# PSUM copies and shifts divided between ScalarE and VectorE by a table, a row flag added with the residual, and a key mask in 32-row matmuls

### What does this kernel compute?

```python
def _attention(xq, xkv, wq, wk, wv, wo, mask_bhqk):
    Q = _split_heads(xq @ wq)
    K = _split_heads(xkv @ wk)
    V = _split_heads(xkv @ wv)
    scores = jnp.einsum('bhqd,bhkd->bhqk', Q, K) / jnp.sqrt(jnp.float32(D_K))
    scores = jnp.where(mask_bhqk, scores, -jnp.inf)
    attn = jax.nn.softmax(scores, axis=-1)
    out = jnp.einsum('bhqk,bhkd->bhqd', attn, V)
    return _merge_heads(out) @ wo
...
x_mha = _attention(x, x, mha_wq, mha_wk, mha_wv, mha_wo, self_mask)       # A0
x = _layer_norm(x + x_mha, g1, b1)
x_cmha = _attention(x, encoder_output, cmha_wq, cmha_wk, cmha_wv, cmha_wo, kv_pad_mask)   # A1
x = _layer_norm(x + x_cmha, g2, b2)
x_ff = jax.nn.relu(x @ ff_w1 + ff_b1) @ ff_w2 + ff_b2                      # F0
x = _layer_norm(x + x_ff, g3, b3)
...
```

### What does the change do?

A table, SPLIT, decides for every copy out of PSUM and every shift whether VectorE or ScalarE does it, and both engines have code for every kind. Counted in the table, VectorE gets 22 of 48 shifts, 4 of 12 key copies, 2 of the 4 value copies without bias, 5 of 24 query copies, 6 of 24 o_raw, 11 of 24 o_t, 2 of 16 x_t and 2 of the 4 hidden halves of F0. The flag of a wholly masked row was added to the softmax sums of each head before the reciprocal; now the maximum over the heads gives one flag for a row, and it is added with the residual, in the same instruction. The key mask of A1, which is the same for all rows, is added through a left operand whose 32-row bands hold ones in their first row, in four matmuls of 32 rows instead of 128. The orders of all engines and the bank places are new. The filler matmuls are 12 + 3 + 4 instead of 12 + 3 + 4 + 2 + 2; the 3 stand ahead of another step.

```diff
+SPLIT = """
+00001111001000001011100001101010010010000001000100000011001000010010001110011000011000010010010111000100101000001010
+1000110000110100100001100010100110010000
+"""
+_split = iter("".join(SPLIT.split()))
+ON_VECTOR = {(lane, *beat): next(_split, "0") == "1" for lane in range(2 * B) for beat in either_lane(lane)}
...
+        def either(x, *beat):
+
+            return (by_vector if (x, *beat) in BY_VECTOR else by_scalar)[beat[0]], NTH[(x, *beat)]
...
                     for j in range(GROUPS):
-                        nc.tensor.matmul(bank((x, "S", s, j))[:], id16[:], group_mask(x, s, j),
+                        every = group_rows(j) if ATTN[s]["mask"] == "key" else slice(0, 128)
+                        left = first_rows if ATTN[s]["mask"] == "key" else id16
+                        nc.tensor.matmul(bank((x, "S", s, j))[:], left[every, :], group_mask(x, s, j)[every],
                                          start=True, stop=False, skip_group_check=True)
...
-                        pe.wait_ge(done["q_t"], nth(x, "q_t", s, c))
+                        pe.wait_ge(*either(x, "q_t", s, c))
...
+                            if s in biased:
+                                act.wait_ge(keys_biased, 2 * nth(0, "key_bias", s))
+                                for c in range(KC):
+                                    ins = nc.scalar.activation(k_eo[x, s][:, c, odd, :], src[:, c, :], ACT.Identity,
+                                                               scale=parity[:, odd:odd + 1], bias=k_bias[s][:, odd, c:c + 1])
...
+                nc.vector.memset(first_rows[:], 0.0).then_inc(rows_made, 1)
+                dve.wait_ge(rows_made, 1)
+                for j in range(GROUPS):
+                    nc.vector.memset(first_rows[32 * j:32 * j + 1, :], 1.0).then_inc(rows_made, 1)
...
                     dve.wait_ge(done["max"], max(nth(x, "max", s, j) for j in range(GROUPS)))
-                    nc.vector.tensor_scalar(nan_flag[x][:], neg_max[x][:], OVERFLOW, 0.0, ALU.mult, ALU.mult
+                    nc.vector.tensor_reduce(row_max[x][:], neg_max[x][:].rearrange("p j n -> p (j n)"), AX_X, ALU.max
+                                            ).then_inc(rows_reduced, 1)
+                    dve.wait_ge(rows_reduced, nth(x, "flag", s))
+                    nc.vector.tensor_scalar(nan_flag[x][:], row_max[x][:], OVERFLOW, 0.0, ALU.mult, ALU.mult
                                             ).then_inc(done["flag"], 1)
...
-                    total = heads[:, :, DH:DH + 1]
-                    if ATTN[s]["nan"]:
-                        dve.wait_ge(done["flag"], nth(x, "flag", s))
-                        nc.vector.tensor_tensor(sums[x][:, own].unsqueeze(2), total,
-                                                nan_flag[x][:].rearrange("p j n -> p (j n)")[:, own].unsqueeze(2), ALU.add).then_inc(sums_made, 1)
-                        dve.wait_ge(sums_made, turn(VECTOR_ORDER, (x, "o_norm", s, half), [t for t in ATTN if ATTN[t]["nan"]]))
-                        total = sums[x][:, own].unsqueeze(2)
-                    nc.vector.reciprocal(recip[x][:, own].unsqueeze(2), total).then_inc(recip_made, 1)
+                    nc.vector.reciprocal(recip[x][:, own].unsqueeze(2), heads[:, :, DH:DH + 1]).then_inc(recip_made, 1)
...
-                    nc.vector.tensor_tensor(x_sum[x][:], src[:, 0:D], residual[:], ALU.add).then_inc(done["sum"], 1)
+                    if s in ATTN and ATTN[s]["nan"]:
+                        dve.wait_ge(done["flag"], nth(x, "flag", s))
+                        nc.vector.scalar_tensor_tensor(out=x_sum[x][:], in0=src[:, 0:D], scalar=nan_flag[x][:, 0:1], in1=residual[:],
+                                                       op0=ALU.add, op1=ALU.add).then_inc(done["sum"], 1)
+                    else:
+                        nc.vector.tensor_tensor(x_sum[x][:], src[:, 0:D], residual[:], ALU.add).then_inc(done["sum"], 1)
...
```

More of the change, by code:

```diff
@@ L136, in tensor_lane, with either_lane @@
         yield from (("nT", s, 0), ("oT", s, 1), ("O", s, 0), ("nT", s, 1), ("O", s, 1))
+def either_lane(lane):
+    if lane >= B:
+        for s in CONTEXT_STAGES:
+            yield "k_eo", s
+            if not ATTN[s]["b"]:
+                yield "v", s
+        return
+    for s in STAGES:
+        yield "x_t", s
+        if s in FFN:
+            if not FFN[s]["gelu"]:
+                yield from (("h_t", s, 0), ("h_t", s, 1))
+            continue
+        yield from (("q_t", s, 0), ("q_t", s, 1))
+        if ATTN[s]["kv"] == "self":
+            yield "k_eo", s
+        yield from (("shift", s, j) for j in range(GROUPS))
+        if ATTN[s]["kv"] == "self" and not ATTN[s]["b"]:
+            yield "v", s
+        yield from (("o_raw", s, 0), ("o_raw", s, 1), ("o_t", s, 0), ("o_t", s, 1))
+SPLIT = """
[4 more added lines that the diff above has]
+ON_VECTOR = {(lane, *beat): next(_split, "0") == "1" for lane in range(2 * B) for beat in either_lane(lane)}
 def vector_lane(lane):
@@ L144, in vector_lane @@
                 yield "pairs", "in"
-            if ATTN[s]["b"]:
-                yield from (("k_eo", s), ("v", s))
+            if ON_VECTOR[lane, "k_eo", s]:
+                yield "k_eo", s
+            if ATTN[s]["b"] or ON_VECTOR[lane, "v", s]:
+                yield "v", s
         if lane == B:
@@ L149, in vector_lane, with mine @@
         return
+    def mine(*beats):
+        return [beat for beat in beats if ON_VECTOR.get((lane, *beat))]
     yield "masks", "in"
     for s in STAGES:
+        yield from mine(("x_t", s))
         if s == "A3":
             yield "floor", "in"
+        if s in FFN:
+            yield from mine(("h_t", s, 0), ("h_t", s, 1))
         if s in ATTN:
+            yield from mine(("q_t", s, 0), ("q_t", s, 1), ("k_eo", s), ("v", s))
             if ATTN[s]["kv"] == "self" and ATTN[s]["b"]:
-                yield "k_eo", s
+                yield "v", s
             for j in range(GROUPS):
@@ L160, in vector_lane @@
                 yield "max", s, j
[L161 to L165, removed]
+                yield from mine(("shift", s, j))
             if ATTN[s]["nan"]:
                 yield "flag", s
+            yield from mine(("o_raw", s, 0), ("o_raw", s, 1))
             yield from (("o_norm", s, 0), ("o_norm", s, 1))
+            yield from mine(("o_t", s, 0), ("o_t", s, 1))
         yield "sum", s
@@ L174, in scalar_lane @@
 def scalar_lane(lane):
[L176 to L193, removed]
+    own = [beat for beat in either_lane(lane) if not ON_VECTOR[(lane, *beat)]]
+    if lane < B:
+        own += [("exp", s, j) for s in ATTN for j in range(GROUPS)]
+        own += [("h_t", s, half) for s in FFN if FFN[s]["gelu"] for half in range(2)]
+        steps = ["x_t", "q_t", "k_eo", "shift", "v", "exp", "o_raw", "o_t", "h_t"]
+        own.sort(key=lambda beat: (STAGES.index(beat[1]), steps.index(beat[0])))
+    yield from own
 def pool_lane(x):
@@ L223 @@
 TENSOR = """
[L224 to L228, removed]
+00100111100110001010000000101110121104001011020010110200100211001010000130000030201020111010100020000013000013113110
@@ L229 @@
+01120013010100100100011000120100100021301020001000001000001010001010000000001030101000101003000121000114000111100001
+11000012102110113210001120101000000000101010101001003002003014111001111011101100101101101000000100001010101000010014
+13001110121012100102101100101001000100011000011000001110101000100201140000101210001011100011011011001010020100010010
+0100100100001010001000000000
 """
 VECTOR = """
-00101011040012120100010000101010101000001010100010000000203012101200010000000012101110000m00001110000000001010101020
@@ L240 @@
-0100
+00100201001011101100101110101000021001000010100100101020300011000011131000121110100100000000000030001010000020100110
+00000200001000001011120011103011102000101001001010010000000011101302111010101030010000001010100011000010121211101001
+0010020000000000100012111000110100141010111010010010000100010000001010100000
 """
 POOL = """
-10002024232220330031100021313020102000001010000010100000001010101010000010100000
+10002000210010242210002210213030213120000030101010100010001000001010000010000010
@@ L249 @@
 PLACES = """
-01234567012345670243026735426173540261750463275104367512753012715276015427635041237654027135642071354265402715361536
-21045276043527106435720431642351702617241372413743576423576423567016705423136703167023514672305164237506154601753275
-463012463051273460517324
+01234567015276431021035271304256173042561370452106527342637450213506157340157346017540672340567234056271603715465461
+04630746017436201543607214635740631047365341652341657240136572401360423157065730625746201537462015374620467210435643
+564237623501467235014673
 """
 WARM = """
-c0000000000030000000000000000000000000000000000000000000000000000000000000000000000000000000000000000000000000000000
-00000000000000000000000000000000000000000000000000400000000000000000000000000000000000000000000000002000000000000000
-00002000000000
```

(82 more changed lines are left out.)

54 lines of the change are left out of this document (23 added, 31 removed).

### Where does the old version spend its time?

The page is one execution under the profiler, slowest core; times in us unless marked ns, Lnnn a source line. Parts: engine busy times, 40 slices in busy tenths (PEclk is TensorE's granted clock), DMA queues, the critical chain, the costliest instruction groups (busy, mean ns, idle before and its releaser), DMA issues.

```text
span 185.1 us, 3928 instructions; the slowest of 8 cores (180.5 to 185.1 us)
## 1 busy us (share of the span) xinstructions
PE 164.5 (89%) x1415; PEld 124.6 (67%) x1415; DVE 114.2 (62%) x310; ACT 94.0 (51%) x278; POOL 34.4 (19%) x60
## 2 busy tenths in 40 slices
PE   8498899997989999999899998768896998987994
PEld 3294677864679898677576865456753777647983
DVE  2012936839989653669668999896626679465001
ACT  2043994449822442569435666126782248926520
POOL 3000000415718932100130001320002300014000
PEclk9879999999999999999999999995899999999999
DMA  6999999999997200000000000000000000000001
GB/s 71 224 254 270 371 355 284 234 327 298 289 358 322 85 1 0 5 0 0 5 0 5 0 0 4 0 0 0 0 5 0 0 4 0 4 0 0 4 0 57
DMA packets 4738, 17.75 MB, mean 96 GB/s; under 512 B 752, under 2 KB 2032, under 8 KB 3568
## 3 DMA queue, kind: packets, MB, share of 16 engines
q1 hardware_dynamic: 4432, 16.98, 29.2%
q10 hardware_dynamic: 288, 0.52, 1.8%
HBM read 17.24 MB, written 0.26 MB: 95 GB/s over the span
## 4 chain that ended last, share of the span: by engine, by line
PE 65%; DVE 14%; ACT 8%; issue 6%; DMA 4%; POOL 1%; SPq 0%; DVEq 0%; POOLq 0%
PE bank L682 19%; PE bank L675 16%; PE bank L668 16%; PE bank L724 6%; PE bank L715 4%; PE bank L737 4%; DMA x_hat<-in_x 4%; DVE neg_max L935 3%; ACT probs L848 2%; ACT probs L854 2%; DVE probs L941 1%; ACT weight L848 1%; DVE bn L986 1%; DVE recip L963 1%; DVE x_t L965 1%
## 5 line engine op out<-in xcount | busy, mean ns | idle before, releaser
L935 DVE TENSOR_REDUCE neg_max<-bank 128x4 f32<-128x512 f32 x40 | 25.6, 682 | 17.1 <-PE bank L724 17.1
L854 ACT ACTIVATE probs<-bank 128x512 f32<-128x512 f32 x48 | 26.8, 611 | 4.8 <-PE bank L668 4.6
L848 ACT ACTIVATE probs<-bank,neg_max 128x128 f32<-128x128 f32 x80 | 22.5, 396 | 8.2 <-DVE neg_max L935 8.2
L668 PE MATMUL bank<-id,probs 128*128 128x128 f32 x160 | 22.7, 287 | 2.7 <-ACT probs L848 2.0
L668 PEld LDWEIGHTS bank<-id,probs 128*128 128x128 f32 x160 | 18.5, 147 | 7.8 <-ACT probs L848 3.1
L682 PEld LDWEIGHTS bank<-x_t,weights_A 128*128 128x128 f32 x128 | 17.5, 211 | 3.3 <-issue 3.0
L682 PE MATMUL bank<-x_t,weights_A 128*128 128x128 f32 x128 | 18.7, 300 | 1.1 <-ACT x_t L824 1.1
L614 POOL TENSOR_TENSOR root<-var_eps,halves 128x1 f32<-128x1 f32 x10 | 5.5, 548 | 74.4 <-DVE var_eps L994 74.3
L824 ACT COPY x_t<-bank 128x256 f32<-128x256 f32 x16 | 6.0, 374 | 23.2 <-PE bank L668 23.1
L724 PE MATMUL bank<-k_eo_A,q_t 32*128 32x256 f32 x192 | 14.4, 420 | 1.3 <-ACT q_t L837 1.3
L682 PE MATMUL bank<-x_t,weights_F 128*128 128x128 f32 x128 | 15.0, 276 | 0.6 <-ACT x_t L824 0.6
(11 more groups left out here) (88 smaller groups left out, 248.3 us busy)
## 6 DMA issues: line engine op xcount, KB each, us to landing
weights_F<-in_weights_F SPq DMA_DIRECT2D x2, 2052.0 KB, 21.6
weights_A<-in_weights_A SPq DMA_DIRECT2D x4, 1026.0 KB, 19.4
weight<-in_fside SPq DMA_DIRECT2D x2, 1024.0 KB, 20.1
rows_A<-in_rows_A SPq DMA_DIRECT2D x3, 512.0 KB, 22.2
weights_A<-in_weights_A SPq DMA_DIRECT2D x1, 1024.0 KB, 9.7
rows_F<-in_rows_F SPq DMA_DIRECT2D x2, 384.0 KB, 22.0
rows_A<-in_rows_A SPq DMA_DIRECT2D x1, 768.0 KB, 26.9
weights_A<-in_weights_A ACTq DMA_DIRECT2D x2, 256.0 KB, 7.4
```

The costliest lines, as they stand in the source:

```text
L668: mm = nc.tensor.matmul(dst[:, 128 * c:128 * c + 128], src[:, 128 * c:128 * c + 128], id32[:], start=True, stop=True, is_transpose=True)
L848: ins = nc.scalar.activation(scores_at(x, s, j)[:, GH * j + n, :], src, ACT.Identity, bias=neg_max[x][:, j, n:n + 1])
L854: nc.scalar.activation(probs[x][:, slots(j), :].rearrange("p n q -> p (n q)"), bank((x, "T", s, j))[:], ACT.Exp).then_inc(done["exp"], 1)
L935: nc.vector.tensor_reduce(neg_max[x][:, j, :], src, AX_X, ALU.max, negate=True).then_inc(done["max"], 1)
```

### How long did it take before?

| what | before |
|---|---|
| time, median of 2 runs | 187.02 us (186.52 to 187.53) |
| the profiled execution's own time | 186.89 us |
| its span on the slowest core | 185.1 us |
| spans of the eight cores | 180.5 to 185.1 us |
| PE busy | 164.5 us (89%), 1415 matmuls |
| DVE busy | 114.2 us (62%), 310 instructions |
| ACT busy | 94.0 us (51%), 278 instructions |
| POOL busy | 34.4 us (19%) |
| chain that ended last | PE 65%, DVE 14%, ACT 8%, issue 6%, DMA 4%, POOL 1% |

### What was expected?

The prediction took TensorE to bound the kernel, busy for 164.5 of 185.1 us. Its terms summed as 187.0 - 1.6 (key mask) - 1.2 (flag) - 1.2 (key copies) = 183.0 us, with a range of 179.0 to 187.0 us.

### What happened to the run time?

The kernel now needs 6.5% less time.

The changed kernel takes 175.71 us (median of 11 runs) against 187.36 us of the kernel before (10 runs): a ratio of 0.935, with a 95% interval of 0.930 to 0.941. It is faster by some 12 us, three times what was forecast, and lies outside the range.

The account below looks back on a forecast made before the run.

Parts of the forecast that it names:

- the sum: Whole kernel: 187.0 less 1.6 (mask), 1.2 (flag) and 1.2 (key copies) makes 183.0 us; no term for the new orders.
- The key mask: On TensorE, eight 128-row mask matmuls cut to 32 rows: 2.1 us to about 0.5, saving 1.6 us.
- The flag off the path: Between transpose and normalisation, the flag addition goes: 0.20 us each for 6 of 16 halves, 1.2 us saved.
- Key copies to ScalarE: From 110 to 130 us, eight of twelve key copies on ScalarE, against four before: 1.2 of VectorE's 1.65 us saved.
- The way to a slower time: New orders and fewer fillers open two more low-clock gaps, 2.8 us each; flag and key-copy savings vanish; near 191 us.

### Why was the prediction wrong?

The prediction was 183.0 us, with 179 to 187; the kernel took 175.7. The direction was right, on two operations that are worth about what the sum gave them (3 to 4 us), and the size a third of the truth. The main cause of the outcome is the new order of the steps on the engines: the kernel before, with the same instructions on the same engines and only reordered (and 11 fillers fewer), took 176.15 us, 0.9425 of before, where the whole change took 0.935.

- **The sum gave the new orders nothing.** This is the step that failed. The prediction took TensorE to wait for little in most stretches, looked for its waits from 110 to 130 us, and named the orders only as a way to lose. But TensorE was idle for 20.6 us in all, and the order made part of that: with the kernel before only reordered, the idle time fell to 15.3 us. In the first attention TensorE waited 1.13 us for a shift, since the scores of both items came ahead of the first row maximum (15.35 us) and filled all eight PSUM banks; in the changed kernel the scores of one item come first, the maxima begin at 13.82 us, the wait is gone, and the first product with the values begins at 20.64 us instead of 23.65, with no instruction of TensorE ahead of it made cheaper. For the whole change the sum is 5.1 us less idle time and 6.1 us less busy time. Of the busy time the key mask is 1.3 us and four fillers fewer about 1.0; that the rest shrinks with the waits, as a matmul alone takes longer than one in a row (below), is a reading that no run isolates.
- **The key mask: 1.6 us saved.** The mechanism was right and the size nearly: 2.1 us became 0.8, not 0.5, as the eight matmuls run four at a time and not 5.6. In the changed kernel the saving comes home, together with the next one. In the old orders it didn't: with the two operations alone, in the old orders, the kernel took 187.21 us (1.005 of before), and TensorE's wait for the shifts grew from 2.1 to 3.1 us.
- **The flag off the path: 1.2 us.** In the new orders it seems worth more than forecast. With both operations put back into the changed kernel, TensorE waited 3.5 us for normalised outputs instead of 0.8, the mask took 2.0 us instead of 0.8, and the cores at 0.99 to 1.00 of the clock took 3.7 us longer; added to the reordered kernel before, with an order of their own, the two gained 2.9 us. The sum had 2.8 us for both.
- **Key copies to ScalarE: 1.2 us out of the stretch from 110 to 130 us.** No run shows this gain. TensorE was busy for 15.64 of these 20 us before and for 15.58 after, though other steps fall there now; and with orders that one and the same search found, the kernel with the whole table (170.79 to 174.78 us) is not told from the one without it (171.67 to 173.87 us), which leaves room for 1.2 us either way. As the prediction said, VectorE wasn't relieved.
- **The way to a slower time, two more gaps at a low clock,** came in part and cost little: on the slowest core the granted clock was 0.83 from 120 to 130 us, where it had been 0.72, and a new stretch of 0.83 stands from 30 to 40 us, with TensorE busy for 7.68 of the ten.

What stays open: the change's own orders were made for its table, so they can't be priced apart from it. Those orders with the old engines gave 1.004 of before, and the table in the old orders 1.104. That the orders are the cause rests on the other orders, which gave 11.0 us with neither table nor operations, and on the table, which showed no gain over 3 us.

### What carries over to other kernels?

Where every engine serves a fixed list, follow each wait of the busiest engine back to the step that starts what it waits for, and ask whether that step could stand earlier, and whether the work behind the wait has its input and a place to write. Here all eight PSUM banks were full of scores, and an earlier first set of scores closed the gap. A cheaper operation ahead of such a wait mostly makes the wait longer (1.3 us saved on the mask, 1.0 us more wait). Don't price a reordering at zero: look at the idle time of the busiest engine, and test the order apart from the edits that come with it. An order is fitted to one division of the work, and moving steps between engines without a new order cost 10% here. Order first and trim afterwards: the same two operations were worth nothing in the old orders and 3 to 4 us in the new ones.

### What did the hardware show?

A transpose of 128x128 alone takes 0.30 us of TensorE (kernel before, core 1, at 113.96 us, with idle time on both sides), and in a row of 24 each costs 0.12 us (2.90 us for 24 in the changed kernel); the profile models the ends of matmuls. So work that is scattered between waits shows more busy time, and the "busy" share of a page can hide part of what waiting costs. The Trainium skill, "TensorE: Matmul & The Clock Gate", section "Step-by-step: what each phase is for", says that the drain of one matmul overlaps the filling for the next in a stream, and that a single one can't hide it; these two numbers agree.

Four matmuls in different bands of 32 rows ran side by side at an unchanged length of 381 ns each: eight took 0.8 us instead of 2.1. The Trainium skill, "TensorEngine Tiling (Array Packing)", section "Key Properties", says that different tiles can compute in parallel, and this trace agrees.

On the slowest cores the granted clock was low in or right behind stretches in which TensorE had gaps: 0.72 from 120 to 130 us in the kernel before (busy for 7.71 us, and for 7.93 of the ten ahead), 0.83 there in the changed one (8.93 behind 6.65), and 0.71 and 0.78 from 110 to 130 us in the reordered kernel before, where TensorE was busy for only 6.23 of the first 10 us. A gap didn't always bring it: core 1 of the kernel before, with 7.55 and 7.69 us in the same windows, kept 1.00. These are means over 10 us of the two levels, 1.2 and 2.4 GHz. The reordered kernel kept its 11 us in spite of it.
